# Graph attention on one core: where masks, maxima, sums and one normalized tile are worked in the slots

### What does this kernel compute?

```python
h = jnp.maximum(_layernorm(x, axis=-1), 0.0)
q = (h @ Wq + bq).reshape(b, n, H, HD)
k = (h @ Wk + bk).reshape(b, n, H, HD)
v = (h @ Wv + bv).reshape(b, n, H, HD)
scores = jnp.einsum('bqhd,bkhd->bhqk', q, k) / jnp.sqrt(jnp.float32(HD))
scores = scores + (1.0 - adj)[None, None, :, :] * -1000000000.0
attn = jax.nn.softmax(scores, axis=-1)
out = jnp.einsum('bhqk,bkhd->bqhd', attn, v).reshape(b, n, d)
return x + out @ Wo + bo
```

### What was edited?

- In slot 3 of each element (H_AT) the second mask is written by ScalarE and no longer by TensorE, and the first one is written by VectorE (`seed_first`, at the end of its slot 2) and no longer by ScalarE. In that slot VectorE also takes the first maximum ahead of the low part of a projection, and TensorE turns the normalized rows after the second quarter of its job.
- One of the four normalized tiles of an element is computed in slot 2 of the next eight, where it was slot 0.
- From slot 118 on (LIGHT_SLOT) TensorE adds the second and fourth mask in every slot, ScalarE writes the others, and the third one ahead of the first exponential. From slot 122 on TensorE had added all masks; now it adds the first only where the slot has no job.
- GpSimd adds two of four key tiles of the first group; TensorE adds the other two with more products with ones. The sums of the last group over the last two key tiles are issued earlier.
- The output rows have two buffers; the load of an element's rows waits for the stores of two elements before.

```diff
--- before.py
+++ after.py
@@ -46,9 +46,13 @@
     H_AT = 3
     SUMS_BEHIND = 5
 
+
     SCALAR_SOON = (1, 4, 5, 6)
     SCALAR_FOURTH = (1, 5)
-    SCALAR_SECOND = (1, 4, 5, 6)
+    SCALAR_SECOND = (1, 3, 4, 5, 6)
+
+    VECTOR_FIRST = (3,)
+    LIGHT_SLOT = SLOTS * (B - 1) - 2
     WARM_UP = 68
     KEEP_WARM = 10
     STEPS = 8
@@ -115,7 +119,7 @@
         inv_cols = sb("inv_cols", [P, N // HD])
         inv_sum = sb("inv_sum", [P, N // HD, HD])
         attnT = [[sb(f"attnT{i}{g}", [P, N]) for g in range(DT)] for i in range(2)]
-        y = sb("y", [P, TT, D])
+        y = [sb(f"y{i}", [P, TT, D]) for i in range(2)]
 
         def bank(name):
             return ctx.enter_context(nc.psum_tensor(name, [P, N], fp32))
...
@@ -225,12 +230,20 @@
         def by_matrix(q):
 
             s, j = divmod(q, G)
-            return ((j == 1 and s % SLOTS not in SCALAR_SECOND) or (j == 3 and s % SLOTS not in SCALAR_FOURTH) or q < 2
-                    or s >= SLOTS * B - MAX_AHEAD)
+            if s >= SLOTS * B - MAX_AHEAD:
+
+                return j in (1, 3) or (j == 0 and job_at(s)[0] is None)
+            if s >= LIGHT_SLOT:
+
+                return j in (1, 3)
+            return (j == 1 and s % SLOTS not in SCALAR_SECOND) or (j == 3 and s % SLOTS not in SCALAR_FOURTH) or q < 2
+
+        def by_vector(q):
+            return not by_matrix(q) and q % G == 0 and q // G % SLOTS in VECTOR_FIRST and q // G < LIGHT_SLOT
 
         def seeds(q):
 
-            return sum(not by_matrix(i) for i in range(q + 1))
+            return sum(not by_matrix(i) and by_vector(i) == by_vector(q) for i in range(q + 1))
 
         def group_summed(s):
 
@@ -266,7 +279,7 @@
 
             if b < 3:
                 return [None, [-5, -5, -4, -4], [4] * TT][b]
-            return [SLOTS * (b - 3) + i for i in (6, 6, 7, 8)]
+            return [SLOTS * (b - 3) + i for i in (6, 6, 7, 10)]
 
         def tiles_at(s, slots):
 
@@ -288,9 +301,13 @@
 
             return (s + MAX_AHEAD) * G + max_order(s).index(j) + 1
 
+        def added_blocks(n):
+
+            return TT - 1 if 0 < n < GROUPS - 1 else 1
+
         def adds(n, k, j):
 
-            return (n * (TT - 1) + k - 1) * G + j + 1
+            return (sum(added_blocks(i) for i in range(n)) + k - 1) * G + j + 1
 
         block = ctx.enter_context(nc.Block())
 
@@ -343,13 +360,14 @@
                                  max_rows[g][:, part, :].bitcast(fp32)).then_inc(max_stacked[g], 16)
 
             def load_residual(b):
-                wait(sp, stored, 32 * b)
-                sp.dma_start(y[:, :, :], x_tiles[b]).then_inc(res_loaded, 16)
+
+                wait(sp, stored, 32 * (b - 1))
+                sp.dma_start(y[b % 2][:, :, :], x_tiles[b]).then_inc(res_loaded, 16)
 
             def store(b, n):
                 wait(sp, job_taken[f"o{n}"], b + 1)
                 tiles = slice(2 * n, 2 * n + 2)
-                sp.dma_start(out_tiles[b][:, tiles, :], y[:, tiles, :]).then_inc(stored, 16)
+                sp.dma_start(out_tiles[b][:, tiles, :], y[b % 2][:, tiles, :]).then_inc(stored, 16)
 
             load_x(2)
             stack_up(0)
...
@@ -434,7 +452,8 @@
             def residual(b):
                 wait(pool, res_loaded, 16 * (b + 1))
                 pool.wait_ge(c_ready, 1)
-                pool.tensor_tensor(y[:, :, :], y[:, :, :],
+                rows = y[b % 2]
+                pool.tensor_tensor(rows[:, :, :], rows[:, :, :],
                                    c_row[:, :].unsqueeze(1).to_broadcast([P, TT, D]), ALU.add).then_inc(res_ready, 1)
 
             pool.wait_ge(split_hi_ready, 3)
@@ -446,8 +465,7 @@
                     residual(b - 1)
                 if g == 1 and has(b + 3):
                     inverse_deviation(b + 3)
-
-                for k in range(1, TT if n < GROUPS - 1 else 2):
+                for k in range(1, added_blocks(n) + 1):
                     for j in range(G):
                         add(n, k, j)
                     if n == 0 and k == 1:
@@ -526,11 +544,15 @@
                 if n is None:
                     return
                 if n < GROUPS - 1:
-                    wait(pe, added, adds(n, TT - 1, G - 1))
+                    last = added_blocks(n)
+                    wait(pe, added, adds(n, last, G - 1))
+                    wait(pe, probs_ready, (n + 1) * TT * G)
                     guest(s, 3)
-                    for j in range(G):
-                        mm = pe.matmul(ps_max[3][j * HD:(j + 1) * HD, :], ones[:, :], sums[n % DT][:, j, :],
-                                       start=True, stop=True)
+                    for k in range(last, TT):
+                        for j in range(G):
+                            of = sums[n % DT] if k == last else probsT[k]
+                            mm = pe.matmul(ps_max[3][j * HD:(j + 1) * HD, :], ones[:, :], of[:, j, :],
+                                           start=(k == last), stop=(k == TT - 1))
                     mm.then_inc(sums_done, 1)
 
             def add_last(k):
@@ -568,7 +590,7 @@
                         pe.wait_ge(max_rows_ready, 1)
                     pe.matmul(dst[:, :], mask_diag[:, :], maskT[:, k, :], start=True, stop=False)
                 else:
-                    wait(pe, seeded, seeds(q))
+                    wait(pe, seeded_first if by_vector(q) else seeded, seeds(q))
 
                 pe.matmul(dst[:, :], stacks[g][:KROWS, 1, j, k * P:(k + 1) * P], stacks[g][:KROWS, 0, j, :],
                           start=False, stop=True, skip_group_check=not by_matrix(q)).then_inc(scores_done, 1)
@@ -680,16 +702,24 @@
 
             for s in range(FIRST_SLOT, LAST_SLOT):
                 quad(s)
+                if s == LAST_SLOT - 2:
+                    add_last(3)
                 attend(s)
                 add_up(s)
                 if s == LAST_SLOT - 3:
                     add_last(1)
+                    add_last(2)
                 unit(s, 0)
                 job(s, 0)
                 unit(s, 1)
-                turn_h(s)
+
+                late = s >= 0 and s % SLOTS == H_AT
+                if not late:
+                    turn_h(s)
                 job(s, 1)
                 turn_maxima(s)
+                if late:
+                    turn_h(s)
                 unit(s, 2)
                 job(s, 2)
                 unit(s, 3)
@@ -703,9 +733,6 @@
                     value_bias()
                 if s in (-2, -1):
                     keep_warm()
-                if s == LAST_SLOT - 2:
-                    add_last(2)
-                    add_last(3)
             for g in range(DT):
                 last_output(g)
 
@@ -734,6 +761,15 @@
                 dve.tensor_tensor(rows[:, 1, :], turned_bank(n)[:TT * G, :P], rows[:, 0, :].bitcast(fp32),
                                   ALU.subtract).then_inc(max_rows_ready, 1)
 
+            def seed_first(s):
+
+                q = s * G
+                if not 0 <= q < GROUPS * TT * G or not by_vector(q):
+                    return
+                wait(dve, probs_ready, bank_user(q) + 1)
+                dve.tensor_scalar(bank_of(q)[:, :], maskT[:, q // G % TT, :].bitcast(fp32), MASK_SCALE, None,
+                                  ALU.mult).then_inc(seeded_first, 1)
+
             def low_part(s):
 
                 j, b = job_at(s - 1)
@@ -752,14 +788,15 @@
                 n = int(j[1])
                 wait(dve, job_done[j], b + 1)
                 wait(dve, res_ready, b + 1)
-                dve.tensor_tensor(y[:, 2 * n:2 * n + 2, :], ps_job[:, :].rearrange("p (t n) -> p t n", n=D),
-                                  y[:, 2 * n:2 * n + 2, :], ALU.add).then_inc(job_taken[j], 1)
+                rows = y[b % 2][:, 2 * n:2 * n + 2, :]
+                dve.tensor_tensor(rows, ps_job[:, :].rearrange("p (t n) -> p t n", n=D), rows, ALU.add).then_inc(job_taken[j], 1)
 
             def take_last(t):
                 dve.wait_ge(last_done[1], t + 1)
                 if t == 0:
                     dve.wait_ge(res_ready, B)
-                dve.tensor_tensor(y[:, t, :], last_bank[t][:, :D], y[:, t, :], ALU.add).then_inc(last_taken, 1)
+                rows = y[(B - 1) % 2][:, t, :]
+                dve.tensor_tensor(rows, last_bank[t][:, :D], rows, ALU.add).then_inc(last_taken, 1)
 
             def low_h(s):
                 for b, d in halves_h(s):
@@ -836,9 +873,14 @@
                     dve.tensor_tensor(c_row[:, :], ps_job[:, :D], bo_row[:, :], ALU.add).then_inc(c_ready, 1)
                 if s == -7:
                     dve.wait_ge(bias_ready, 1)
-                low_part(s)
                 n = group_summed(s)
-                maximum(s, 0)
+
+                if s >= SLOTS and s % SLOTS == H_AT:
+                    maximum(s, 0)
+                    low_part(s)
+                else:
+                    low_part(s)
+                    maximum(s, 0)
                 maximum(s, 1)
                 maximum(s, 2)
                 if n is None:
@@ -850,6 +892,7 @@
                     invert(n)
```

(14 more changed lines are left out.)

### What does the profiler show before the change?

How to read it: one execution, slowest core, us unless ns; L and a number is a source line. 1 busy time by engine, 2 the same in 40 slices (tenths; PEclk the granted TensorE clock), 3 DMA queues, 4 the chain that set the end, 5 groups by cost and what they waited for, 6 DMA issues and landing times.

```text
span 669.5 us, 13160 instructions
## 1 busy us (share of the span) xinstructions
PE 643.9 (96%) x3799; PEld 373.0 (56%) x3799; DVE 523.2 (78%) x1448; ACT 572.7 (86%) x1080; POOL 555.1 (83%) x532
## 2 busy tenths in 40 slices
PE   8987999999999999999999999999999999999798
PEld 8653655555555555555555555656565555545354
DVE  4977878888797888878788887888888778778522
ACT  4468999999898999989999998989999898989652
POOL 5227998989988898998989899998989899687982
PEclk9999999999999999999999999999999999999999
DMA  7541643646534364552536464353545434244502
GB/s 228 126 96 54 157 106 98 158 112 163 123 90 117 92 163 112 152 131 88 131 91 158 111 171 116 92 129 84 158 112 143 112 104 96 75 127 111 143 18 79
DMA packets 61062, 79.12 MB, mean 118 GB/s; under 512 B 9152, under 2 KB 35904, under 8 KB 60992
## 3 DMA queue, kind: packets, MB, share of 16 engines
q1 hardware_dynamic: 60992, 78.29, 45.2%
HBM read 19.01 MB, written 8.39 MB: 41 GB/s over the span
## 4 chain that ended last, share of the span: by engine, by line
PE 81%; ACT 6%; issue 4%; DVE 3%; POOL 2%; DMA 2%; SPq 1%; ACTq 0%; POOLq 0%
PE ps_attn L519 17%; PE ps_prob L573 15%; PE ps_job L630 9%; PE ps_max L495 8%; PE ps_job L647 7%; PE ps_prob L569 6%; PE ps_job L640 6%; PE ps_max L573 4%; PE ps_max L532 4%; ACT probsT L879 3%; PE ps_max L602 2%; DVE masked_out L725 2%; DMA stacks<-parts 2%; POOL sums L432 2%; PE ps_job L461 1%
## 5 line engine op out<-in xcount | busy, mean ns | idle before, releaser
L725 DVE CUSTOM_DVE_ANT_0 masked_out<-ps_max,mask 128x512 f32<-128x512 f32 x512 | 323.5, 683 | 26.9 <-PE ps_max L495 26.8
L432 POOL TENSOR_TENSOR sums<-sums,probsT 128x512 f32<-128x512 f32 x248 | 310.3, 1295 | 0.5 <-ACT probsT L879 0.4
L879 ACT ACTIVATE probsT<-ps_prob 128x512 f32<-128x512 f32 x384 | 225.5, 592 | 35.3 <-PE ps_prob L573 29.2
L432 POOL TENSOR_TENSOR sums<-probsT 128x512 f32<-128x512 f32 x128 | 160.8, 1290 | 79.5 <-ACT probsT L879 79.5
L573 PE MATMUL ps_prob<-stacks 98*128 98x512 f32 x384 | 170.3, 444 | 3.6 <-ACT ps_prob L892 3.5
L519 PE MATMUL ps_attn<-probsT,v_sb 128*32 128x512 f32 x1024 | 136.5, 605 | 0.9 <-DVE attnT L792 0.9
L573 PEld LDWEIGHTS ps_prob<-stacks 98*128 98x128 f32 x384 | 72.1, 188 | 114.8 <-ACT ps_prob L892 77.3
L892 ACT ACTIVATE ps_prob<-maskT 128x512 f32<-128x512 f32 x213 | 127.7, 599 | 2.9
L879 ACT ACTIVATE probsT<-ps_max 128x512 f32<-128x512 f32 x128 | 76.4, 597 | 6.2 <-PE ps_max L573 0.9
L892 ACT ACTIVATE ps_max<-maskT 128x512 f32<-128x512 f32 x122 | 72.2, 592 | 7.8 <-DVE row_max L725 7.8
L495 PE MATMUL ps_max<-parts 32*128 32x512 f32 x512 | 68.6, 493 | 10.2 <-ACT probsT L879 7.3
(11 more groups left out here) (118 smaller groups left out, 917.5 us busy)
## 6 DMA issues: line engine op xcount, KB each, us to landing
stacks<-parts SPq DMA_DIRECT2D x384, 128.0 KB, 2.4
y<-in_x_dram SPq DMA_DIRECT2D x16, 512.0 KB, 4.0
out_dram<-y SPq DMA_DIRECT2D x32, 256.0 KB, 2.5
x_in<-in_x_dram SPq DMA_DIRECT2D x15, 512.0 KB, 3.9
adj_raw<-in_adj_dram SPq DMA_DIRECT2D x1, 1024.0 KB, 7.8
stacks<-max_rows SPq DMA_DIRECT2D x64, 8.0 KB, 1.8
x_in<-in_x_dram SPq DMA_DIRECT2D x4, 128.0 KB, 2.1
wq_raw<-in_L_gnn_Wq_dram SPq DMA_DIRECT2D x1, 256.0 KB, 3.8
```

What stands on the lines that cost most here:

```text
L432: pool.tensor_tensor(sums[g][:, j, :], first, probsT[k][:, j, :], ALU.add).then_inc(added, 1)
L725: dve.tensor_tensor_reduce(masked_out[i % 2][:, :], ps_max[j][:, :], mask[:, t, :], 1.0, -3e38, ALU.add, ALU.max, row_max[n % DT][:, j, t: ...
L879: act.activation(probsT[k][:, j, :], bank_of(q)[:, :], ACT.Exp).then_inc(probs_ready, 1)
```

### What were the times without the change?

| what | value |
|---|---|
| time, median of 3 runs | 672.98 us (671.21 to 674.21) |
| the profiled execution | 671.27 us, its span 669.5 us |
| TensorE busy | 643.9 us (96%) |
| weight loads of TensorE busy | 373.0 us (56%) |
| ScalarE busy | 572.7 us (86%) |
| GpSimd busy | 555.1 us (83%) |
| VectorE busy | 523.2 us (78%) |
| mean granted clock of TensorE | 0.997 |

### Did it help?

Change in run time: -0.93%.

The changed kernel took 666.34 us (median of 5 runs, 665.59 to 667.0); the kernel before took 671.21 us beside it (5 runs, 669.79 to 674.21). By these medians it is 4.9 us less, a ratio of 0.9927. The ratio on record is 0.9907, 95% interval 0.9886 to 0.9928. It fits the median of all 29 runs of the kernel before (672.66 us) and not that of the five: 6.3 us less, with an interval of about 4.8 to 7.7 us, so the 4.9 us lie at its lower end. The profiled execution has a span of 665.2 us, and TensorE's mean granted clock is 0.997 as before.

The account below looks back on a forecast made before the run. TensorE was taken to bound the kernel. The terms 3.4 + 4.5 + 0.6 + 2 + 1 + 1 + 0.3 summed to 12.8 us, taken as 12, so 661 us, range 656.5 to 667.

Parts of the forecast that it names:

- One mask fewer on TensorE in slot 3 of each element: Slot 3, steady part: TensorE loses the second mask matmul, worth 0.23 us, 15 times, 3.4 us gained.
- moving a normalized tile from ScalarE's slot 0 to slot 2: Steady part: takes about 0.5 us from ScalarE ahead of TensorE's wait for exponentials; 4.5 of 5.8 us expected to go.
- The idle time of 0.61 us in ScalarE's slot 2: Slot 2, steady part: ScalarE idles 0.61 us for TensorE, where the moved normalization of about 0.5 us was put.
- moves a load that is off the path: nothing: Output rows: the second output buffer only moves a load off the path, so it was forecast to gain nothing.
- The end: Last slots: shorter slots, fewer masks, clock and earlier last sums, forecast as 4.3 us with the clock.
- writing the third mask earlier: Slots 118 to 121: shortens slots of about 4.4 us by up to 0.6 us each, 2 us gained.
- fewer masks: Last ten slots: 8 masks fewer in the last six, 3 more in the four before, net about 1 us gained.
- earlier last sums: End of the kernel: the last sums come earlier, 0.3 us gained.
- The clock: End, 620 to 640 us: with idle time gone TensorE's clock may not fall, 1 us of the possible 2 gained.
- The start: First sums: the 2.63 us wait for GpSimd ends, but eight more two-pass products cost time; 0.6 us gained.
- The way to the other side: Slot 3: VectorE's mask delays its maxima, TensorE stands 1 us in each of 15 elements, 677 us; chance of slower 0.03.

### Why the prediction had the side right and the size too large

The forecast was 661 us, in a range of 656.5 to 667; the kernel took 666.34. The 12 us forecast were taken from 672.98 us, the first median of the kernel before; beside the changed kernel it took 671.21 us. The gain, 4.9 us by these medians and 6.3 us by the ratio on record, was about half of the forecast, and one of its two main sources had been put at nothing. That the time fell inside the range owes much to luck: with the output rows in one buffer, which the forecast held to be worth as much as two, it is 669.19 us.

- **Main cause of the gain.** Two parts carry it. With the masks of slot 3 put back alone (TensorE adds the second again) the kernel took 668.94 us, 2.6 us more than changed; with the output rows in one buffer again, alone, it took 669.19 us, 2.85 us more. With the last slots put back alone it took 667.00 us, 0.7 us more, and with the normalized tile back in slot 0 alone 666.19 us, no difference. Taken at a mean clock of 1.000 alone, the four come to 2.8, 2.85, 0.8 and 0.0 us. The parts add up to 6.0 us, without the start, for a measured gain of 4.9 or 6.3. How far they are independent is open, and not all runs had the same stalls (which elements are hit was not followed up): the trace of the kernel before lost 1.7 us to the stalls that the second buffer ends, that of the changed kernel with one buffer 3.0 us, by the start of slot 118 (615.22 us, and 612.19 us with two).

- **One mask fewer on TensorE in slot 3 of each element: right, but for the first element.** Forecast as 0.23 us, 15 times, 3.4 us; putting the masks back cost 2.6 us. In 14 elements it is 0.23 us as forecast (5.27 us, and 5.50 us with the old masks), 3.2 us; in the first element it is a loss of 0.49 us (5.59 and 5.10 us). Against the kernel before only 0.18 us a time are left, since a product there now waits for an operation of VectorE that was put behind a maximum.

- **The step that failed most: that moving a normalized tile from ScalarE's slot 0 to slot 2 ends TensorE's wait ahead of slot 2, 4.5 us.** The wait stayed at 5.7 us, 14 times, and moving the tile back changed nothing (666.19 us). I had taken ScalarE's being busy all through slots 0 and 1 for a backlog handed from slot to slot. It isn't: in slot 1 ScalarE starts over at TensorE's first scores. TensorE computes them, then ScalarE takes exponential, mask, exponential, exponential, 3.02 us in all to TensorE's next products, while TensorE has 2.6 us of work. Taking an operation off ScalarE ahead of those scores (VectorE writes the first mask there, 667.51 us) left the wait at 5.7 us; taking the mask out of the chain and giving it to TensorE (664.14 us) ended the wait, and slot 1 fell from 5.43 to 5.19 us. The idle time of 0.61 us in ScalarE's slot 2, into which the tile was to fit, was true and worth nothing.

- **The step that failed the other way: the second output buffer "moves a load that is off the path: nothing".** The load is off the path, but SyncE issues all DMAs in one order, and behind its wait for the stores (27.9 us in 15 waits before, none after) stood the twelve operand copies, which must have been read before ScalarE may write the next projection's high part. They are issued 1.7 us earlier now (12.9 us ahead of slot 34, 11.2 us before). The Trainium skill, in "DMA: Bandwidth & Descriptors", section "Anatomy of one DMA — SWDGE (gpsimd) path", says of DMAs in general that "any semaphore wait happens on the issuing sequencer before dispatch". The trace agrees, here for SyncE: it stood 1.8 us before it issued the load of the output rows, and issued the copies behind it only then. In the waits of the kernel before, ScalarE's wait for those copies was there to be read, 2.7 us in 3 times: rare, and so overlooked. With one buffer again ScalarE waited six times, 3.9 us, and with two in none of the traces.

- **The end: forecast as 4.3 us with the clock, worth 0.7 us (667.00 us with it undone).** The forecast was 2 us from writing the third mask earlier, 1 us from fewer masks, 1 us of clock (below) and 0.3 us from earlier last sums. The chain read for slots 119 and 120 was right, 4.4 us became 3.7 us each. But slot 121 grew from 5.14 to 5.72 us, because TensorE now waits 0.47 us for GpSimd's sums, and slot 125 from 5.65 to 5.94 us, with a wait of 0.53 us for them. GpSimd had been full there all along (19.09 of 20 us), and I read that row only for TensorE's idle time. Of the masks taken off TensorE, therefore, little was left: slots 122 to 126 took 21.1 us in all, 21.4 before. Bringing the last sums forward put 0.9 us more of products ahead of the last scores (1.83 us, where 0.97 us stood before); TensorE then stood 0.72 us for the last exponential, and from slot 127 to the end it took 15.04 us instead of 14.38: 0.7 us lost where 0.3 us were forecast as gain.

- **The clock: forecast as 1 us back.** In the two traces nothing came back: the granted clock was 0.92 between 618 and 640 us in both, and in both it fell to 0.50, the lower of its two levels (1.2 GHz), at the products of slot 122, ahead of which TensorE had stood 0.86 and 1.27 us. That standing alone does not decide it: with one output buffer TensorE stood the same 1.27 us there and the clock stayed at 1.00. Over all runs it is mixed. The mean clock was 1.000 in 1 of 24 runs of the kernel before that stood beside the experiments and below 0.996 in 14 of them; of the five runs of the changed kernel it was 1.000 in three and 0.997 in two. The kernel before took 671.5 us in its nine runs at 0.997 and 673.5 us in its nine at 0.995; the changed one took 666.8 us at 0.997 and 666.1 us at 1.000. So at equal clock (0.997) the change is worth 4.6 us, and what the gain has beyond that goes with the clock. Which edit keeps it up wasn't settled: with the last slots put back it was 1.000 in three of six runs. Where the stretch ran at 1.00 (with one buffer, the tile back, or the old masks of slot 3), slot 122 took 3.1 us instead of 4.5, but slot 125 took 6.8 us instead of 5.9, since GpSimd's sums were not ready: the four slots 122 to 125 took 17.3 us at full clock and 18.0 us without, so in the changed kernel a fall there costs about 0.6 us.

- **The start: forecast as 0.6 us.** The wait of 2.63 us for the first sums is gone and slot 5 fell from 9.45 to 8.43 us, 1.0 us by the traces; the edit was not run alone. Slot 3 rose from 5.11 to 5.59 us, but that belongs to the exchange of the masks: with it undone slot 3 took 5.10 us, and slot 5 still 8.41 us.

- **The way to the other side, VectorE late behind its new mask, did not come about** in the steady part: against the kernel before, none of the eight slots of an element grew. It did once, in slot 3 of the first element: TensorE waited 1.00 us for VectorE's low part, which came behind the new mask, and 0.41 us with the old masks. Feared were 1 us in each of 15 elements.

### What carries over to other kernels?

When an engine waits once per period, follow the chain backwards to the point where the waited-for engine itself had to wait for the first one; here only operations behind that point counted, and ScalarE, busy as it was ahead of it, had no backlog to hand on. A wait ahead of a DMA in an in-order issuing queue delays every DMA behind it, so buffers are to be judged by what stands next in the queue and not by whether their own load is on the path. And before a row of short slots is made shorter, compare with the work of each other engine over the same slots: GpSimd's 17.3 us over four slots were the floor here, by the traces.

### What was not expected of the hardware?

A mask product costs TensorE 0.23 us from its start to the next one's where its neighbours are of the kind of the scores, but 0.42 us where it stands behind a two-pass product of 256 columns (291.51 to 291.93). That does not make it worth 0.42 us: with the mask gone, the scores stand in its place and take 0.42 us to the next start (290.28 to 290.70), and leaving the mask out gained 0.23 us a slot. It is the slot, not the row alone, that shows what leaving a product out is worth.

The times went with the mean clock: 24 runs of the kernel before ranged from 670.37 us (at 1.000) over a median of 671.5 us at 0.997 and of 673.5 us at 0.995 to 673.85 and 675.23 us (at 0.992). Between 0.997 and 0.995 lie 2.0 us, which is 40% of this change's 4.9 us, so the mean clock is worth reading beside each time.
